# Graph network on one core: broadcast rows issued by another engine's queue, own part added by TensorE in batch norm, weighted sum formed already transposed in logit attention

**Profiler page.** The page is one execution under the profiler, slowest core; times in us unless marked ns, Lnnn a source line. Parts: engine busy times, 40 slices in busy tenths (PEclk is TensorE's granted clock), DMA queues, the critical chain, the costliest instruction groups (busy, mean ns, idle before and its releaser), DMA issues. The chain is left out here.

```text
span 3793.1 us, 24229 instructions
## 1 busy us (share of the span) xinstructions
PE 1824.7 (48%) x6762; PEld 1051.9 (28%) x6763; DVE 2091.2 (55%) x4245; ACT 589.9 (16%) x1506; POOL 2522.3 (66%) x2660
## 2 busy tenths in 40 slices
PE   0245524552110114776776775875442454554653
PEld 0223312332000002443553443543221232221221
DVE  6657736765321334775886775886664676111111
ACT  0112213222000001221332221321000001000000
POOL 0267756761777776777774777774777574777776
PEclk9856656665555556887887887886665666676776
DMA  3343334331223221223221223222335332223221
GB/s 98 116 112 106 104 56 119 110 92 47 56 56 54 55 56 47 56 55 52 55 57 39 58 59 52 59 60 63 107 104 107 85 108 60 53 53 50 55 53 44
DMA packets 137561, 268.18 MB, mean 71 GB/s; under 512 B 50792, under 2 KB 82691, under 8 KB 135242
## 3 DMA queue, kind: packets, MB, share of 16 engines
q0 software_dynamic: 96096, 235.86, 26.1%
q1 hardware_dynamic: 40362, 20.09, 2.0%
q10 hardware_dynamic: 960, 10.60, 0.7%
HBM read 243.41 MB, written 22.95 MB: 70 GB/s over the span
## 5 line engine op out<-in xcount | busy, mean ns | idle before, releaser
L1314 POOL DMA_INDIRECT rows<-convolution_rows,sources x850 | 815.3, 959 | 310.0 <-issue 257.8
L156 POOL DMA_INDIRECT rows<-second_rows,sources x425 | 401.1, 944 | 213.1 <-issue 129.2
L156 POOL DMA_INDIRECT rows<-attention_rows,sources x425 | 402.7, 948 | 187.0 <-issue 128.6
L156 POOL DMA_INDIRECT rows<-last_rows,sources x425 | 401.2, 944 | 170.8 <-issue 129.2
L740 POOL DMA_INDIRECT rows<-first_rows,source_rows x425 | 403.3, 949 | 156.8 <-issue 128.0
L1814 DVE TENSOR_TENSOR rows<-rows,edge_weights 128x1024 f32<-128x1024 f32 (+6 forms) x65 | 66.7, 1026 | 443.8 <-DMA rows<-last_rows,sources 439.3
L1340 PE MATMUL node<-one_over_count,messages 128*128 128x128 f32 x1700 | 275.4, 339 | 54.9 <-ACT messages L1398 54.9
L1327 PE MATMUL message<-conv_edge_w,meta_T 128*128 128x512 f32 (+3 forms) x468 | 260.0, 641 | 86.7 <-DVE messages L1467 79.9
L1174 DVE TENSOR_REDUCE acc<-rows 128x128 f32<-128x1792 f32 (+15 forms) x25 | 94.8, 3792 | 359.4 <-DMA rows<-second_rows,sources 359.4
L1340 PEld LDWEIGHTS node<-one_over_count,messages 128*128 128x128 f32 x1700 | 271.4, 254 | 75.8 <-ACT messages L1398 71.2
L1785 PE MATMUL edge_weights<-L_edge_w,meta_T 128*128 128x512 f32 (+3 forms) x234 | 164.4, 842 | 235.9 <-DVE rows L1814 232.9
(11 more groups left out here) (389 smaller groups left out, 3591.2 us busy)
## 6 DMA issues: line engine op xcount, KB each, us to landing
rows<-convolution_rows,sources POOLq DMA_INDIRECT x850, 2.5
rows<-first_rows,source_rows POOLq DMA_INDIRECT x425, 2.6
rows<-second_rows,sources POOLq DMA_INDIRECT x425, 2.5
rows<-attention_rows,sources POOLq DMA_INDIRECT x425, 2.8
rows<-last_rows,sources POOLq DMA_INDIRECT x425, 2.5
edge_records<-records ACTq DMA_DIRECT2D x1, 6240.0 KB, 16.2
convolution_rows<-new_rows SPq DMA_DIRECT2D x50, 64.0 KB, 1.6
attention_rows<-new_rows SPq DMA_DIRECT2D x25, 128.0 KB, 1.7
```

Source lines behind the costliest of these rows:

```text
L156: nc.gpsimd.indirect_dma_start(out=G[:, at[t] + f - OFF[t], 0:width], out_offset=None, in_=table, in_offset=bass.IndirectOffsetOnAxis(ap=K ...
L1314: nc.gpsimd.indirect_dma_start(out=G[:, uat[u] + k, :], out_offset=None, in_=K.tb[i], in_offset=bass.IndirectOffsetOnAxis(ap=K.idx[:, f0 + ...
```

**Old kernel.**

- median time: 3793.95 us
- profiled execution, own time: 3794.69 us
- its span: 3793.1 us
- mean granted TensorE clock: 0.686
- TensorE products busy: 1824.7 us (48%)
- VectorE busy: 2091.2 us (55%)
- ScalarE busy: 589.9 us (16%)
- GpSimd busy: 2522.3 us (66%)
- in the first 90 us: VectorE idle for the last of the loads: 26.8 us
- batch norm stage: about 877 to 925 us
- logit pass, gathers: about 2640 to 3172 us
- GpSimd waiting for the weighted sum in that pass: 24.3 us, 2 times
- one reduction of the four partial sums there (VectorE): 0.68 us

**Task.**

```python
# layer 0 ends in a batch norm; layer 1 begins with a layer norm and projects nodes
x = x + batch_norm(gat(relu(layernorm(x))))           # bias, gamma, beta
h = relu(layernorm(x))
x_comb = concat([x, edge_agg])                        # "own part": edge_agg @ W1[128:], bias
neigh = segment_sum(x_comb[src], dst)
h = (x_comb + neigh) @ W1 + b1 ...
# attention of layer 2 (8 heads of 16)
logits = (q[dst] * k[src]).sum(-1) * scale + (edge_attr @ ew + eb)
pe = exp(logits - amax[dst]); ssum = segment_sum(pe, dst)
w = pe / clip(ssum[dst], 1e-06)
o = segment_sum(w[:, :, None] * v[src], dst)
o = group_norm(o.reshape(n, D) @ ow + ob, an_g, an_b)
return h + o
```

**Patch.** The 23 broadcast rows and the bias row are issued by ScalarE's queue under a semaphore of their own. In batch norm, the own part is added in PSUM by a product with the identity, and ScalarE copies the sum out, instead of an addition on VectorE. In the logit pass, the weighted rows are the stationary operand, one product per slot, so that the sum lands transposed; the weights are divided by their sum ahead of the multiplication with the rows, and the reduction, the scaling and the transpose behind it are gone.

```diff
@@ -192,7 +192,7 @@
 
     s_w, s_p, s_z = B.sem("weights_loaded"), B.sem("patterns_made"), B.sem("zeroed")
     s_v, s_a, s_t = B.sem("vector_chain"), B.sem("silu_made"), B.sem("small_product")
-    s_bd, s_pad = B.sem("blocks_zeroed"), B.sem("pad_rows_stored")
+    s_bd, s_pad, s_row = B.sem("blocks_zeroed"), B.sem("pad_rows_stored"), B.sem("rows_loaded")
     K.ident = B.sb("ident", [P, P])
     K.ones = B.sb("ones", [P, P])
     K.identb = B.sb("identb", [P, P], BF16)
@@ -277,9 +277,6 @@
                 load(be[:, :], A["L1_gnn_be"].rearrange("(d a) -> d a", a=1))
                 load(K.b1[:, :], A["L1_gnn_b1"].rearrange("(d a) -> d a", a=1))
                 load(te[:, :], A["L2_gnn_t_emb"].rearrange("(c p) -> p c", p=P))
-            for name in ROWS:
-                load(K.r[name][:, :], A[name].partition_broadcast(P))
-            load(K.r["L0_gnn_bias"][:, :], A["L0_gnn_bias"].rearrange("h f -> (h f)").partition_broadcast(P))
             load(tw[:, :, :], A["L2_gnn_tm_w"].rearrange("(c p) d -> p c d", p=P))
             for j, name in enumerate(("L0_gnn_att_src", "L0_gnn_att_dst")):
                 load(att[:, j, :], A[name].rearrange("h f -> (h f)").partition_broadcast(P))
@@ -301,7 +298,12 @@
 
         @block.scalar
         def _(ac):
+            for name in ROWS:
+                ac.dma_start(K.r[name][:, :], A[name].partition_broadcast(P)).then_inc(s_row, 16)
+            ac.dma_start(K.r["L0_gnn_bias"][:, :],
+                         A["L0_gnn_bias"].rearrange("h f -> (h f)").partition_broadcast(P)).then_inc(s_row, 16)
             ac.wait_ge(s_w, loads[0])
+            ac.wait_ge(s_row, 16 * (len(ROWS) + 1))
             nc.scalar.activation(tes[:, :], te[:, :], ACT.Silu).then_inc(s_a, 1)
             for i in range(2):
                 nc.scalar.activation(K.silub[i][:, :], K.r[f"L2_gnn_c{i + 1}_bt"][:, :], ACT.Silu).then_inc(s_a, 1)
@@ -331,6 +333,7 @@
             ve.wait_ge(s_p, 3)
             link(nc.vector.tensor_copy(K.identb[:, :], K.ident[:, :]))
             ve.wait_ge(s_w, loads[0])
+            ve.wait_ge(s_row, 16 * (len(ROWS) + 1))
             for j in range(2):
                 link(nc.vector.tensor_tensor(prod[:, j, :], K.w0[:, 0:D], att[:, j, :], ALU.mult))
                 link(nc.vector.tensor_reduce(K.w0[:, D + 4 * j:D + 4 * j + 4],
@@ -1067,16 +1070,8 @@
                 nc.vector.scalar_tensor_tensor(out=nb[:, t0:t0 + CB, 1], in0=mv[:, :, 0], scalar=-1.0, in1=rs[:, 0, :],
                                                op0=ALU.mult, op1=ALU.mult).then_inc(s_ln, 1)
 
-            def rows(c):
-                for t in range(c * CB, (c + 1) * CB):
-                    ve.wait_ge(s_mm, t + 1)
-                    nc.vector.tensor_tensor(K.own[:, t, :], pm[t % 2][:, 0:D], K.own[:, t, :], ALU.add).then_inc(s_ev, 1)
-
-            norm(0)
             for c in range(TILES // CB):
-                if c + 1 < TILES // CB:
-                    norm(c + 1)
-                rows(c)
+                norm(c)
 
         @block.scalar
         def _(ac):
@@ -1093,7 +1088,11 @@
                 ac.wait_ge(s_t, t + 1)
                 nc.scalar.copy(hT[:, t % 3, :], pt[t % 2][:, 0:P]).then_inc(s_hc, 1)
 
-            steps(act, copy)
+            def keep(t):
+                ac.wait_ge(s_mm, t + 1)
+                nc.scalar.copy(K.own[:, t, :], pm[t % 2][:, 0:D]).then_inc(s_ev, 1)
+
+            steps(act, copy, keep)
 
         @block.tensor
         def _(pe):
@@ -1107,7 +1106,8 @@
                 pe.wait_ge(s_hc, t + 1)
                 if t >= 2:
                     pe.wait_ge(s_ev, t - 1)
-                nc.tensor.matmul(pm[t % 2][:, 0:D], hT[:, t % 3, :], K.w1a[:, :], start=True, stop=True).then_inc(s_mm, 1)
+                nc.tensor.matmul(pm[t % 2][:, 0:D], K.ident[:, :], K.own[:, t, :], start=True, stop=False)
+                nc.tensor.matmul(pm[t % 2][:, 0:D], hT[:, t % 3, :], K.w1a[:, :], start=False, stop=True).then_inc(s_mm, 1)
 
             steps(turn, project)
 
@@ -1590,25 +1590,22 @@
     s_rows = [B.sem("rows_arrived") for _ in range(NSEM)]
     s_v, s_e, s_ef, s_z, s_x, s_m = (B.sem("vector_chain"), B.sem("edge_logits"), B.sem("edge_logits_free"),
                                      B.sem("logits_ready"), B.sem("weights_made"), B.sem("rows_weighted"))
-    s_acc, s_a, s_at, s_ac, s_ow, s_y = (B.sem("weighted_summed"), B.sem("tile_summed"), B.sem("sum_transposed"),
-                                         B.sem("sum_copied"), B.sem("out_product"), B.sem("out_kept"))
+    s_acc, s_ac, s_ow, s_y = B.sem("weighted_summed"), B.sem("sum_copied"), B.sem("out_product"), B.sem("out_kept")
     s_ys, s_xu = B.sem("out_squared"), B.sem("x_updated")
     with ExitStack() as ph:
         M = Node(nc, B, ph, D)
         G = B.sb("rows", [P, ROOM, 2 * D], F32, ph)
         z = B.sb("logits", [P, 2, max(SLOTS), 8], F32, ph)
         mx = B.sb("maxima", [P, 8], F32, ph)
-        sm = B.sb("sums", [P, 2, 8], F32, ph)
-        acc = B.sb("acc", [P, D], F32, ph)
+        sm = B.sb("sums", [P, 8], F32, ph)
         accT = B.sb("accT", [P, P], F32, ph)
         o = B.sb("out", [P, D], F32, ph)
         osq = B.sb("out_squares", [P, D], F32, ph)
         h = B.sb("h", [P, D], F32, ph)
         g8 = B.sb("node_root", [P, 3, 8], F32, ph)
         pl = [B.ps("edge_logits", [P, 512], ph) for _ in range(2)]
-        pacc = [B.ps("weighted", [P, 512], ph) for _ in range(2)]
         pz = B.ps("weights", [P, 512], ph)
-        pn2 = B.ps("node2", [P, 512], ph)
+        pn2 = [B.ps("node2", [P, 512], ph) for _ in range(2)]
         block = ph.enter_context(nc.Block())
 
         @block.gpsimd
@@ -1631,23 +1628,19 @@
                 q.then_inc(s_e, 1)
 
             def weigh(t):
+
                 pe.wait_ge(s_m, t + 1)
                 if t >= 2:
-                    pe.wait_ge(s_a, t - 1)
+                    pe.wait_ge(s_y, t - 1)
                 n = SLOTS[t]
-                for k in range(0, n, 4):
-                    k1 = min(n, k + 4)
-                    q = nc.tensor.matmul(pacc[t % 2][:, 0:(k1 - k) * D], K.ident[:, :], G[:, at[t] + k:at[t] + k1, D:2 * D],
-                                         start=k == 0, stop=k1 == n, skip_group_check=True)
+                for k in range(n):
+                    q = nc.tensor.matmul(pn2[t % 2][:, 0:P], G[:, at[t] + k, D:2 * D], K.ident[:, :],
+                                         start=k == 0, stop=k == n - 1, skip_group_check=True)
                 q.then_inc(s_acc, 1)
 
             def out(t):
-                pe.wait_ge(s_a, t + 1)
-                if t:
-                    pe.wait_ge(s_y, t)
-                nc.tensor.transpose(pn2[:, 0:P], acc[:, :], K.ident[:, :]).then_inc(s_at, 1)
                 pe.wait_ge(s_ac, t + 1)
-                nc.tensor.matmul(pn2[:, P:2 * P], accT[:, :], K.w["L2_gnn_ow"][:, :], start=True, stop=True,
+                nc.tensor.matmul(pn2[t % 2][:, P:2 * P], accT[:, :], K.w["L2_gnn_ow"][:, :], start=True, stop=True,
                                  skip_group_check=True).then_inc(s_ow, 1)
 
             def project(t):
@@ -1672,8 +1665,10 @@
                                      ACT.Exp).then_inc(s_x, 1)
 
             def out(t):
-                ac.wait_ge(s_at, t + 1)
-                nc.scalar.copy(accT[:, :], pn2[:, 0:P]).then_inc(s_ac, 1)
+                ac.wait_ge(s_acc, t + 1)
+                if t:
+                    ac.wait_ge(s_ow, t)
+                nc.scalar.copy(accT[:, :], pn2[t % 2][:, 0:P]).then_inc(s_ac, 1)
                 ac.wait_ge(s_y, t + 1)
                 nc.scalar.activation(osq[:, :], o[:, :], ACT.Square).then_inc(s_ys, 1)
 
@@ -1712,24 +1707,17 @@
                 nc.vector.tensor_tensor(zt, zt, bc(mx[:, :].unsqueeze(1), [P, n, 8]), ALU.subtract).then_inc(s_z, 1)
                 ve.wait_ge(s_x, t + 1)
                 zt = pz[:, 0:8 * n].rearrange("p (k g) -> p k g", g=8)
-                link(nc.vector.tensor_reduce(sm[:, b, :], zt.rearrange("p k g -> p g k"), AX.X, ALU.add))
-                link(nc.vector.tensor_scalar(sm[:, b, :], sm[:, b, :], 1e-6, None, ALU.max))
-                link(nc.vector.reciprocal(sm[:, b, :], sm[:, b, :]))
+                link(nc.vector.tensor_reduce(sm[:, :], zt.rearrange("p k g -> p g k"), AX.X, ALU.add))
+                link(nc.vector.tensor_scalar(sm[:, :], sm[:, :], 1e-6, None, ALU.max))
+                link(nc.vector.reciprocal(sm[:, :], sm[:, :]))
+                link(nc.vector.tensor_tensor(zt, zt, bc(sm[:, :].unsqueeze(1), [P, n, 8]), ALU.mult))
                 v = rows[:, :, D:2 * D].rearrange("p k (g f) -> p k g f", g=8)
                 nc.vector.tensor_tensor(v, v, bc(zt.unsqueeze(3), [P, n, 8, 16]), ALU.mult).then_inc(s_m, 1)
-
-            def total(t):
-                ve.wait_ge(s_acc, t + 1)
-                if t:
-                    ve.wait_ge(s_at, t)
-                link(nc.vector.tensor_reduce(acc[:, :], pacc[t % 2][:, :].rearrange("p (k d) -> p d k", k=4), AX.X, ALU.add))
```

(6 more changed lines are left out.)

**Outcome.** Change in run time: -0.44%.

| | before | after |
|---|---|---|
| median of the timed runs | 3792.79 us (6 runs) | 3776.29 us (6 runs, 3774.61 to 3776.97) |
| profiled execution, own time | 3794.69 us | 3776.97 us |
| its span | 3793.1 us | 3774.6 us |
| mean granted TensorE clock | 0.686 | 0.692 |
| VectorE waiting for the last load of the start | 26.8 us | 20.2 us |

The kernel became faster, by less than half a per cent: the ratio is 0.9956, with a 95% interval from 0.9943 to 0.9968, which is 16.5 us between the medians. The last two rows of the table are differences of the starts in the next two fences: 927.1 - 877.8 and 910.1 - 870.0 (910.05 unrounded), 3214.1 - 2616.8 and 3194.9 - 2601.6.

A forecast was written before the change was run, and what follows sets the result against it. Three stages, each ended by a barrier, so a gain counts in full only if the stage's last chain shortens: 3794 - 12 (start) - 7.5 (batch norm) + 1.5 (logit attention) = 3776 us, range 3763 to 3789.

The forecast's parts named there:

- The step on batch norm: Batch norm: four VectorE chunk periods shrink by 2.9 us each, last tiles lengthen by about 4 us, net 7.5 us saved.
- The step on the start: Start of the kernel: moving the broadcast rows to ScalarE's idle queue saves 12 us of SyncE's 14.3 us of issuing.
- The step on the logit pass: Logit attention: weighted sum at 41-slot tile adds about 4.5 us, shorter end of pass returns about 3; net 1.5 us lost.
- The danger named: Logit pass: unhidden weight loads, 0.85 us per slot, pass grows some 30 us to 3804 us; chance of slower 0.06.

**Why the time was predicted nearly right, and why its terms were not.**

The forecast was 3776 us, out of a start 12 us shorter, a batch norm 7.5 us shorter and a logit pass 1.5 us longer. The time was 3776.29 us. The direction and the total were right; the total was right by luck, because three errors in its terms cancelled. The traces before and after show 6.6, 9.3 and 4.0 us gained, 19.9 in all, of which 18.5 us reached the span (first to last instruction of the profiled execution) and 16.5 us the median times.

**The main cause of the gain is batch norm, and the start comes next.** The batch norm stage fell from 49.3 to 40.0 us. VectorE paced it, and between two chunks of normalization it had to pass through five additions whose inputs came from TensorE one by one. When VectorE no longer has them, the chunk period is 6.25 us instead of 9.1. That what counts is their place in VectorE's program, not the addition itself, was shown by putting only a copy back to VectorE in the changed kernel, with TensorE still adding: the period went to 10.25 us and the time to 3789.64 us. With the batch norm part alone the stage also took 40.0 us and the kernel 5.5 us less by the medians of the times, 7.9 us less by those of the spans. With the start part alone these were 6.7 and 6.9 us. The order of the two therefore rests on the traces and the spans; the times by themselves do not settle it.

**The step on batch norm had the mechanism right and two sizes wrong.** It counted four shortened periods, 11.6 us. There are three: the second chunk was always normalized ahead of the first additions, so the five starts spanned 33.6 us = 6.25 + 3 x 9.1, and span 25.0 us now, 8.6 less. It then charged 4 us for the last tiles. From the last chunk's start to the next pass's first gather the kernel took 15.7 us before (911.4 to 927.1) and 15.0 us after (895.0 to 910.0), 0.7 less. The extra products cost less than the additions of two chunks that stood there before.

**The step on the start failed in its size: 12 us predicted, 6.6 measured.** It took the 14.3 us in which SyncE issued rows as nearly all saved, since ScalarE's queue was idle. But the issue time was not all that stood between. After the change issues of both queues stall, up to 2.4 us each and often together, and the last load ends VectorE's wait after 20.2 us instead of 26.8. With the rows loaded to half of the partitions only, as many issues but 0.79 MB less, the wait was 12.0 us and the kernel took 3767.91 us. So the number of issues alone does not set the start; what they bring does. With half of each row loaded to all partitions, the same bytes less in as many pieces of 256 bytes instead of 512, the wait was 16.5 us and the time 3771.48 us. So fewer bytes help, and more so in whole pieces; whether the number of the pieces or their length is behind this was not separated, and each wait is that of one trace. The Trainium skill has a rule for this in "DMA: Bandwidth & Descriptors", section "Issuing engines are not separate DMA queues": loads started by several engines run on the same 16 DMA engines, and issuing them from several saves only the issuing time. This case's trace agrees: of 14.3 us of issuing, 6.6 came back.

**The step on the logit pass had the wrong sign: 1.5 us lost predicted, 4.0 gained.** It took 0.37 us per slot for the new form from a stretch in another pass, so 15 to 17.5 us for the tile of 41 slots, and set this against the 11.6 us that the old form had taken there. The two figures belong to different clocks. Two thirds of the borrowed stretch (2.2 of 3.3 us) ran at a granted clock of 0.50, the lower level (1.2 GHz), but less than half of the old form's 11.6 us (5.35 us); the rest ran at 1.00 (2.4 GHz). At the same level the forms cost the same: 0.43 us per slot at 0.50 in both, and 0.22 us (new) and 0.21 us (old) at 1.00. The tile took 10.65 us because the clock rose 2.8 us into it. In other profiled kernels it took 10.45 and 10.35 us with the old form and 11.0 to 11.5 us with the new. Over the pass the two forms kept TensorE busy for 145.6 and 144.9 us. GpSimd's wait for the sum, forecast to grow by 4.5 us, fell by 1.8 us in the two traces compared, and over eight kernels it shows no clear change (23.0 to 24.3 us old, 22.4 to 23.5 us new). What was gained is the end of the pass: its chain lost a reduction, a multiplication and a transpose and fell from 42.6 to 39.6 us, the 3 us that were predicted. The whole pass took 595.4 to 597.3 us in the three kernels with the old form and 592.3 to 593.3 us in the five with the new, so part of the 4.0 us is the scatter of single traces. With the logit part alone the kernel took 2.1 us less, within the noise of the times.

**The danger named, weight loads that do not hide and 0.85 us per slot, did not come.** The new form cost 0.43 us per slot at the lower clock and 0.22 us at the upper, while GpSimd needs 1.25 us per gather. Even 0.85 us is less than 1.25, so by its own figures the danger lacked a reason why TensorE should fall behind.

What stays open: by the times, the three parts alone gain 14.3 us and the whole change 16.5, and each part's gain is uncertain by about 3.5 us. The spans of all executions fit together better: the medians are 6.9, 7.9 and 2.2 us below that of the kernel before (3790.3 us), 17.0 in all, and the whole change is 16.1 us below it (3774.2 us). So no interaction of the parts shows, though one of under some 3 us is not ruled out. Nor was it tested why the gathers of the changed kernel's profiled execution took 3 ns longer each; with the part changes alone they did not.

**What to carry to other kernels.**

Where an engine's program alternates between a long block of its own and short steps that wait for another engine, price the steps by their round trips, count how many of them really stand between two blocks, and give them to an engine with slack. When loads move to a second queue, expect back less than the issue time that was moved, here 6.6 of 14.3 us, and look first whether issues of the one queue already stretch: then fewer bytes can be worth more than another queue, here 8.2 us of the wait. Compare the prices of two instruction forms at the same granted clock; a mean over a stretch with another mix of the two levels can turn an equal cost into a forecast loss. And before a difference of 1 us in one trace is read as the effect of a change, look at the same place in the traces of kernels that did not change there.

**What the runs showed of the hardware.**

- Issues of SyncE's and ScalarE's queues can stretch in step: 2.16 and 2.17 us, then 2.41 and 2.42 us. One queue alone stalled too, up to 3.62 us in the kernel before. With loads of 64 KB and no stall the pitch was 0.47 and 0.48 us with both queues active and 0.47 us for SyncE alone.
- While ScalarE's queue issued rows for 64 partitions, issues on both queues took 0.62 us, against 0.45 and 0.43 us with rows for 128 partitions and no stall. The wait at the start was shorter all the same, 12.0 us against 20.2.
- Loads of 128 pieces of 256 bytes were not as good as loads of 64 pieces of 512 bytes: the wait at the start was 16.5 and 12.0 us for the same bytes, in one trace each, and the time 3771.48 and 3767.91 us.
- In fp32, one product of 128 columns per slot, each with its own weight load, cost TensorE as much as one of 512 columns per four slots: 144.9 and 145.6 us for 425 slots. From start to start an instruction of 128 columns took 0.213 us at a granted clock of 0.50 and 0.112 us at 1.00, one of 512 columns 0.853 and 0.429 us.
